# Cross-attention with split fp16 scores: one pair of PSUM banks for both parts of the maxima, four banks for the scores, minima joined per group

## What was changed

The scores' ring grows from two PSUM banks to four. The two banks for it come from the maxima, whose two parts now use the same pair, so each part's products wait for the reduction of the part before. The minima of a whole group are kept and joined by two operations once per group instead of one per unit, the second of them adding a lift that is now kept for all four units. The queries of groups 2 and 3 are loaded ahead of the loop instead of in its second and third rounds.

```diff
-QRING, BRING, DRING, ERING, SRING = 4, 3, 3, 4, 2
+QRING, BRING, DRING, ERING, SRING = 4, 3, 3, 4, 4
...
-        sa = stack.enter_context(nc.psum_tensor("lead_scores", [P, 2, 1024], F32))
+        sa = stack.enter_context(nc.psum_tensor("lead_scores", [P, 1024], F32))
...
-                sp.wait_ge(m_done, UNITS * (g + 1))
+                sp.wait_ge(m_done, g + 1)
...
             load_q(1)
             sp.wait_ge(pad_zero, 1)
+            load_q(2)
+            load_q(3)
...
-                if 1 < i + 3 < GROUPS:
+                if 3 < i + 3 < GROUPS:
                     load_q(i + 3)
...
-                wait(pe, (amin_done, bmin_done)[piece], n)
+                    wait(pe, bmin_done, n)
+                else:
+                    pe.wait_ge(amin_done, n + 1)
...
-            def row_shift(n):
...
-                nc.vector.scalar_tensor_tensor(out=mrow[:, g % 2, u:u + 1], in0=mins[:, n % 2, 0:1], scalar=mins[:, n % 2, 1:2], in1=lift[:, b:b + 1],
-                                               op0=ALU.min, op1=ALU.add).then_inc(m_done, 1)
+            def row_shifts(g):
...
+                nc.vector.tensor_tensor(least_all[:], mins[:, g % 2, 0], mins[:, g % 2, 1], ALU.min).then_inc(least_done, 1)
+                dve.wait_ge(least_done, g + 1)
+                wait(dve, m_st[g % 2], 16 * (g // 2))
+                nc.vector.tensor_tensor(mrow[:, g % 2], least_all[:], lift[:, b], ALU.add).then_inc(m_done, 1)
...
-                        if ahead is not None:
-                            row_shift(ahead)
+                        if ahead is not None and u == UNITS - 1:
+                            row_shifts(i + LEAD)
```

More of the change, by code:

```diff
@@ L697, in attend @@
         ob = sb("out_rows", [P, 2, UNITS, D], F32)
-        mins = sb("piece_mins", [P, 2, 2], F32)
+        mins = sb("piece_mins", [P, 2, 2, UNITS], F32)
+        least_all = sb("lead_mins", [P, UNITS], F32)
         mrow = sb("row_shift", [P, 2, UNITS], F32)
-        lift = sb("shift_lift", [P, B], F32)
+        lift = sb("shift_lift", [P, B, UNITS], F32)
         rk = sb("row_factor", [P, 4], F32)
-        sa = stack.enter_context(nc.psum_tensor("lead_scores", [P, 2, 1024], F32))
+        sa = stack.enter_context(nc.psum_tensor("lead_scores", [P, 1024], F32))
         sc = stack.enter_context(nc.psum_tensor("scores_t", [P, SRING, 512], F32))
@@ L711, in attend @@
         a_done, b_done, amin_done, bmin_done = (sem(s) for s in ("lead_a_done", "lead_b_done", "min_a_done", "min_b_done"))
-        m_done = sem("row_shift_done")
+        least_done, m_done = sem("lead_min_done"), sem("row_shift_done")
         m_st = [sem(f"row_shift_stored{p}") for p in range(2)]
@@ L862, in lead_scores @@
                             pe.wait_ge(k_hi, KSTEPS * (j + 1))
-                wait(pe, (amin_done, bmin_done)[piece], n)
+                    wait(pe, bmin_done, n)
+                else:
+                    pe.wait_ge(amin_done, n + 1)
                 for lo in (0, 512):
                     cols = min(512, KCOLS - 1024 * piece - lo)
-                    last = nc.tensor.matmul(sa[:, piece, lo:lo + cols], queries(g)[:, HI, u * P:(u + 1) * P],
+                    last = nc.tensor.matmul(sa[:, lo:lo + cols], queries(g)[:, HI, u * P:(u + 1) * P],
                                             ks[:, j % 2, HI, 1024 * piece + lo:1024 * piece + lo + cols], start=True, stop=True)
@@ L985, in least @@
                 dve.wait_ge((a_done, b_done)[piece], n + 1)
-                nc.vector.tensor_reduce(mins[:, n % 2, piece:piece + 1], sa[:, piece, 0:(ACOLS, BCOLS)[piece]], AX.X, ALU.min).then_inc((amin_done, bmin_done)[piece], 1)
-            def row_shift(n):
[L990 to L994, removed]
-                nc.vector.scalar_tensor_tensor(out=mrow[:, g % 2, u:u + 1], in0=mins[:, n % 2, 0:1], scalar=mins[:, n % 2, 1:2], in1=lift[:, b:b + 1],
-                                               op0=ALU.min, op1=ALU.add).then_inc(m_done, 1)
+                nc.vector.tensor_reduce(mins[:, n // UNITS % 2, piece, n % UNITS:n % UNITS + 1], sa[:, 0:(ACOLS, BCOLS)[piece]], AX.X, ALU.min).then_inc((amin_done, bmin_done)[piece], 1)
+            def row_shifts(g):
+                b = g // (HEAD * KVH)
+                dve.wait_ge(amin_done, UNITS * (g + 1))
+                dve.wait_ge(bmin_done, UNITS * (g + 1))
+                nc.vector.tensor_tensor(least_all[:], mins[:, g % 2, 0], mins[:, g % 2, 1], ALU.min).then_inc(least_done, 1)
+                dve.wait_ge(least_done, g + 1)
+                wait(dve, m_st[g % 2], 16 * (g // 2))
+                nc.vector.tensor_tensor(mrow[:, g % 2], least_all[:], lift[:, b], ALU.add).then_inc(m_done, 1)
             def shifted(m):
@@ L1045, in _ @@
             dve.wait_ge(sh.scales_done, 3)
-            nc.vector.reciprocal(lift[:], sh.score_scale[:, 0:B]).then_inc(lift_done, 1)
+            nc.vector.reciprocal(lift[:, :, 0], sh.score_scale[:, 0:B]).then_inc(lift_done, 1)
             dve.wait_ge(lift_done, 1)
-            nc.vector.tensor_scalar(lift[:], lift[:], float(np.log(HEADROOM)), None, ALU.mult).then_inc(lift_done, 1)
+            nc.vector.tensor_scalar(lift[:, :, 0], lift[:, :, 0], float(np.log(HEADROOM)), None, ALU.mult).then_inc(lift_done, 1)
             dve.wait_ge(lift_done, 2)
+            for u in range(1, UNITS):
+                nc.vector.tensor_copy(lift[:, :, u], lift[:, :, 0]).then_inc(lift_done, 1)
+            dve.wait_ge(lift_done, 1 + UNITS)
             for i in range(-LEAD, GROUPS + 1):
```

## The program it belongs to

```python
q = (latents @ Wq).reshape(b, q_len, N_KV_HEADS, N_GROUPS, HEAD_DIM)
k = (hidden_states @ Wk).reshape(b, kv_len, N_KV_HEADS, HEAD_DIM)
v = (hidden_states @ Wv).reshape(b, kv_len, N_KV_HEADS, HEAD_DIM)
scores = jnp.einsum('bqhgd,bkhd->bhgqk', q, k) * scale
attn = jax.nn.softmax(scores.astype(jnp.float32), axis=-1).astype(q.dtype)
out = jnp.einsum('bhgqk,bkhd->bqhgd', attn, v)
```

## The kernel as it stood

| what | value |
|---|---|
| median of three runs | 2386.09 us (2382.19 to 2386.21) |
| the profiled execution: own time, span | 2384.77 us, 2383.0 us |
| TensorE busy, whole span | 2264.9 us, 95% |
| VectorE busy, whole span | 1856.9 us, 78% |
| from 1100 to 1500 us: TensorE, VectorE busy of 400 us | 397.44, 389.03 us |
| joins of the two parts (`row_shift`, line 995), 256 of them | 238.9 us, 933 ns each on average |
| granted TensorE clock, 1100 to 1500 us | 1.00 |

### One profiled run, no edit

How to read it: one execution, slowest core, us unless ns; L and a number is a source line. 1 busy time by engine, 2 the same in 40 slices (tenths; PEclk the granted TensorE clock), 3 DMA queues, 4 the chain that set the end, 5 groups by cost and what they waited for, 6 DMA issues and landing times.

```text
span 2383.0 us, 50764 instructions
## 1 busy us (share of the span) xinstructions
PE 2264.9 (95%) x19024; PEld 1649.7 (69%) x19024; DVE 1856.9 (78%) x2862; ACT 1534.5 (64%) x2746; POOL 1211.2 (51%) x1095
## 2 busy tenths in 40 slices
PE   8999999986999999999999999999999999989995
PEld 6888878862666666666666666666666666767774
DVE  5444433348999788899999999999999999646666
ACT  4333323334888777788888888888888888832221
POOL 1000001103776877777777777777777777820000
PEclk9999999997999999999999999999999999989997
DMA  7554335442212222222212122322122121163220
GB/s 256 159 185 143 122 103 171 145 135 50 53 44 78 53 56 67 53 53 64 57 44 73 44 57 45 72 49 53 48 70 54 48 57 28 33 197 97 88 85 30
DMA packets 254024, 197.80 MB, mean 83 GB/s; under 512 B 46516, under 2 KB 224852, under 8 KB 253812
## 3 DMA queue, kind: packets, MB, share of 16 engines
q1 hardware_dynamic: 243204, 157.58, 23.8%
q0 software_dynamic: 10608, 37.37, 5.2%
HBM read 128.68 MB, written 66.22 MB: 82 GB/s over the span
## 4 chain that ended last, share of the span: by engine, by line
PE 38%; DVE 10%; ACT 6%; issue 5%; POOL 1%; DMA 1%; another core or an unknown queue 0%; DVEq 0%; POOLq 0%; ACTq 0%; SPq 0%
PE out_acc L893 14%; PE scores_t L878 13%; PE attn_acc L1517 5%; PE lead_scores L866 4%; DVE scores_below L1006 3%; ACT probs L921 2%; DVE piece_mins L986 2%; ACT probs_t L930 2%; POOL probs_t L776 1%; DVE values_lo L1020 1%; PE heads_t_psum L1460 1%; DVE work L1393 1%; DVE row_shift L995 1%; ACT values_hi L953 0%; PE gate_up_psum L1489 0%
## 5 line engine op out<-in xcount | busy, mean ns | idle before, releaser
L776 POOL TENSOR_TENSOR probs_t<-probs,probs_t 128x512 f16<-128x512 f32 (+1 forms) x960 | 1108.3, 1163 | 392.6 <-ACT probs_t L930 374.2
L921 ACT ACTIVATE probs<-scores_below,score_scales 128x512 f32<-128x512 f32 (+1 forms) x960 | 686.2, 715 | 270.0 <-DVE scores_below L1006 232.9
L893 PE MATMUL out_acc<-values_hi,probs_t 128*128 128x129 f16 (+1 forms) x7680 | 809.5, 220 | 14.0 <-issue 7.9
L893 PEld LDWEIGHTS out_acc<-values_hi,probs_t 128*128 128x128 f16 (+1 forms) x7680 | 624.2, 97 | 132.7 <-issue 9.9
L893 PE MATMUL out_acc<-values_lo,probs_t 128*128 128x128 f16 (+1 forms) x3840 | 702.6, 218 | 0.0
L1006 DVE TENSOR_TENSOR scores_below<-scores_t,row_shifts_all 128x512 f32<-128x512 f32 (+1 forms) x960 | 648.0, 676 | 39.2 <-PE scores_t L878 24.6
L986 DVE TENSOR_REDUCE piece_mins<-lead_scores 128x1 f32<-128x1024 f32 (+1 forms) x512 | 569.5, 1114 | 53.6 <-PE lead_scores L866 46.7
L930 ACT ACTIVATE probs_t<-probs 128x512 f16<-128x512 f32 (+1 forms) x960 | 589.5, 614 | 0.0
L893 PEld LDWEIGHTS out_acc<-values_lo,probs_t 128*128 128x128 f16 (+1 forms) x3840 | 378.0, 98 | 109.6 <-issue 0.6
L878 PE MATMUL scores_t<-queries_pair,keys_pair 128*128 128x512 f16 (+1 forms) x1440 | 392.6, 382 | 9.6 <-DVE scores_below L1006 9.2
L878 PE MATMUL scores_t<-queries_pair_more,keys_pair 128*128 128x512 f16 (+1 forms) x1440 | 389.6, 379 | 8.2 <-DVE scores_below L1006 7.0
(11 more groups left out here) (172 smaller groups left out, 2091.0 us busy)
## 6 DMA issues: line engine op xcount, KB each, us to landing
queries_scratch<-q_rows SPq DMA_DIRECT2D x32, 512.0 KB, 3.0
row_shifts_all<-row_shift_scratch SPq DMA_DIRECT2D x64, 256.0 KB, 5.3
heads_scratch<-out_rows SPq DMA_DIRECT2D x64, 256.0 KB, 5.4
raw_area<-heads_scratch SPq DMA_DIRECT2D x64, 256.0 KB, 2.8
fresh_area<-keys_scratch SPq DMA_DIRECT2D x16, 929.0 KB, 7.2
values_scratch<-kv_slots SPq DMA_DIRECT2D x56, 256.0 KB
fresh_area<-values_scratch SPq DMA_DIRECT2D x16, 896.0 KB
keys_scratch<-kv_slots SPq DMA_DIRECT2D x48, 256.0 KB
```

The lines of the kernel that those rows point to most:

```text
L776: nc.gpsimd.tensor_tensor(pt[0:n, g % 2, c, LO, :], pe_[0:n, m % ERING, :], pt[0:n, g % 2, c, HI, :], ALU.subtract).then_inc(lo_done, 1)
L893: last = nc.tensor.matmul(oacc[:, n % 2, 0:cols], pt[0:r, g % 2, c, p, u * P:(u + 1) * P], rhs[0:r, j % 2, c, 0:cols], start=c == 0 and te ...
L921: nc.scalar.activation(pe_[0:n, m % ERING, :], dt[0:n, m % DRING, :], ACT.Exp, scale=sh.score_scale[0:n, B + b:B + b + 1]).then_inc(e_done, 1)
```

## Timing with the edit

The edit cost 1.2% of the run time.

The changed kernel took 2415.52 us (median of four runs, 2411.53 to 2416.99) beside 2385.24 us before: the ratio is 1.0124, with a 95% interval of 1.0108 to 1.014, or 30 us more. The profiled execution has a span of 2415.1 us at a mean granted TensorE clock of 0.976.

The account below looks back on a forecast made before the run. TensorE was taken to set the time in the attention stage. 38 us added by the shared banks, 18 us of waits removed and the start about even gave 2386 + 20 = 2406 us, between 2372 and 2436.

Parts of the forecast that it names:

- TensorE sets the time, and the joins on VectorE are mostly off the path: Attention stage: TensorE almost never idles, and VectorE follows it, so removing 239 us of joins from VectorE gains little.
- The distance between the parts grows from 1.76 to about 1.9 us, 0.15 us a unit, 38 us in all: Shared maxima banks: second part's products await the first's reduction, 1.87 to 1.9 us apart; 0.15 us over 256 units.
- 18 us of waits for the subtraction vanish: TensorE's 17.8 us idle before transposed scores, nearly all for VectorE's subtraction, is given back with a ring of four banks.
- a late subtraction would add to the wait: At the first part's reduction VectorE has time to follow, but a late subtraction would lengthen TensorE's wait; no size given.
- The start of the stage comes out even: First eight units, with nothing to fill the gap, each 1 to 2 us longer, eating most of 11 us from earlier loads.
- The forecast way to a faster kernel: Reduction always done when the second part is due, so only the waits vanish: 2362 us; chance of faster 0.22.

## Looking back

### Why the prediction was right, and the term that was off

A "stop" below is the distance between the starts of two matmuls of TensorE less what the first one's shape takes back to back, counted after the start of the stage, in traces of one execution each on one chip.

The main cause of the 30 us is the wait that the shared pair of banks makes: in each unit the matmuls of the second part of the maxima stand still on TensorE until VectorE has reduced the first part. With the two parts only exchanged, so that the shorter reduction fits into the time that TensorE has work for, the kernel took 2390.73 us instead of 2413.21 us on the same chip; that is 22.5 us of a loss of 28 us there.

**TensorE sets the time, and the joins on VectorE are mostly off the path: right.** VectorE's busy time fell by 26 us of 400, and TensorE still did 252 chunks instead of 257. With the joins and the early loads changed and the banks left as before, the kernel took 0.9983 (0.9967 to 1.0) of the time before; with the banks alone changed it took 1.0107 (1.0089 to 1.0126).

**The distance between the parts grows from 1.76 to about 1.9 us, 0.15 us a unit, 38 us in all: right.** The timeline has 1.92 us. Of the stops counted in the changed kernel after the stage's start, 245 in number, the middle one is 0.152 us; 245 such stops are 37 us.

**18 us of waits for the subtraction vanish: wrong, in two ways.** The stops before the transposed scores were 26.4 us, not 17.8: the profile's idle time leaves out what the modelled end of the matmul before covers. They did fall to about 2 us, but half came back at another place: 26 of the 245 stops are longer than 0.3 us and hold 13.4 us beyond the 0.152 us that every unit pays (17.3 less 26 x 0.152). In all 26 VectorE was late for the reduction: it started it 0.24 to 2.5 us after the matmuls were done, straight behind a subtraction. The prediction had named this, saying that a late subtraction would add to the wait, but had put no time to it. With the short part first, where the wait of every unit is gone, 23.5 us of stops are left in 59 units, nearly the 26.4 us of before. So, as far as these traces show, four banks and the joins per group moved VectorE's lateness from one wait to another and hardly shortened it.

**The start of the stage comes out even: right, but not by the early loads.** The load of queries, 11.2 us of waiting, is no longer waited for, and the first eight units, which now run their parts one after the other, take 35.7 us instead of 23.6. The first 15 chunks were scored 58.3 us after the first maxima instead of 57.7, and 58.9 instead of 56.6 in another pair of executions. The longer units alone would have covered the load: with only the banks changed and the loads as before nothing waited for it, and the 15 chunks took 57.7 us on another chip. The early loads show there where the banks are left as before: 52.8 us.

**The sum.** The forecast was 38 added, 18 removed, 20 us. Counted on the one chip it is 50.8 us of stops before the maxima added and about 25 removed before the scores, 26 us, with 28 us measured. The terms were too small on both sides, by 13 and 7 us, and the errors partly cancel. The forecast way to a faster kernel was that the reduction is always done when the second part is due, for 2362 us; no sum was given for that figure, and the 18 us alone would have made 2368 us. With a first reduction of 1.23 us it is late in nearly every unit; with one of 1.01 us it is done in all but 59, and that kernel was still no faster than the one before.

What stays open: the 5.5 us (2390.73 less 2385.21) that the kernel with the short part first still stands above the one before. Its stops before the products from 700 to 1100 us, where GpSimd also splits output weights, were 21.1 us beside 15.9 us, which would be the size of it; this was read from one execution each and not tried. Nor was it tried to put the reduction ahead of the subtraction in VectorE's order, which bears on the 13.4 us of late reductions.

### What to carry to other kernels

A buffer taken from a producer turns "the other half is free" into a round trip through the consumer: add up the producer's end, the consumer's whole operation and both hand-overs, and compare it with the work that the producer has in between; here 1.92 us against 1.76 us decided the change, and exchanging a long and a short half removed the stop in most units (59 instead of 245). Waits seen on an engine that follows the bottleneck are not removed by a deeper ring, if the engine then is late at the next hand-over instead. On TensorE take throughput from a count of finished pieces and lost time from the starts of matmuls. The waits of weight loads show where and how often it stops, but not how much it loses: from 1100 to 1900 us they fell from 26.1 to 23.6 us, while the stops by the starts of matmuls rose from 12 to 24 us.

### What the runs showed of the hardware

A very small operation on VectorE can take as long as one on GpSimd. The timeline of the changed kernel has the two operations of a join:

```profile
1501.17 1.16 POOL L777 TENSOR_TENSOR probs_t<-probs,probs_t 128x512 f16<-128x512 f32 x1 [0.23 <-ACT probs_t L935]
...
1501.25 1.09 DVE L998 TENSOR_TENSOR lead_mins<-piece_mins 128x4 f32<-128x4 f32 x1
...
1502.38 0.16 DVE L1001 TENSOR_TENSOR row_shift<-lead_mins,shift_lift 128x4 f32<-128x4 f32 x1
```

The first ends with GpSimd's operation, after 1.09 us; the second, of the same shape, falls between two of GpSimd's and takes 0.16 us. The single joins of before averaged 933 ns, from 199 to 1611 ns, and 0.22 us where GpSimd had nothing to do. The Trainium skill ("SBUF — State Buffer", Who interferes with whom) says that a VectorE `tensor_tensor` with both inputs in SBUF contends with GpSimd's reads; these rows agree. Here the cost lay off the path.

VectorE also stood idle now and then for 1 to 3 us with no releaser that the profile names: 3 us in all in the attention's steady part of the changed kernel, 6 us before, and 27 us in the execution with a pair of banks for each part again. What it waited for is open.
